# Destination rows taken at a block's end, and scatters first at an expert border, in a graph-attention and mixture-of-experts kernel

### What is the reference?

```python
x = x + gnn(layernorm(x), adj, adj)                  # 1354 nodes, 256 wide
x = x + ffn(layernorm(x))

def ffn(x):                                          # 16 experts, 4 for each token
    gate_out = x @ gate_w + routing_bias
    top_v, top_i = top_k(gate_out, 4)
    weights = softmax over the chosen 4, zero elsewhere
    out = swiglu(x, sw1, sw2, sw3)                   # the shared expert
    for e in range(16):
        out = out + swiglu(x, w1[e], w2[e], w3[e]) * weights[..., e:e + 1]
    return out

def swiglu(x, w1, w2, w3):                           # 256 -> 1365 -> 256
    a = x @ w1
    return a * sigmoid(a) * (x @ w2) @ w3
```

### What does the change do?

VectorE's wait for the landed scatters and its copies into `dest` and `wcol` move from the eighth step of a block to its end, behind the last `hl` and the low halves of the next rows. On GpSimd the low halves of pieces 7 and 8 no longer run before the first scatter of a border, but behind the first and the second scatter; both halves of pieces 9 and 10, which stood there, run behind the last scatter. For the first routed expert the order stays as it was.

```diff
+    LOW_EARLY = [j for j in LOW_POOL if j not in HIGH_POOL]
...
-        TAKE_META = 7
...
                 for q in range(size):
                     add_tile(q)
-                    if nxt is not None and q < len(HIGH_POOL):
-                        split_late(nxt, HIGH_POOL[q])
+                    if nxt is not None and q < len(LOW_EARLY):
+                        split_low(nxt, LOW_EARLY[q])
+                if nxt is not None:
+                    for j in HIGH_POOL:
+                        split_late(nxt, j)
...
             def expert(e, nxt):
...
-                if nxt is not None:
-                    split_early(nxt, pool.snap(block_no, min_val=NSH, max_val=NSH + MAX_ROUTED // 2))
                 kind_now = final_kind(pool, regs)
...
             def compute(g, t, size, e, nxt, regs=None):
...
-                    if e is not None and c == TAKE_META:
-
-                        dve.wait_ge(y_stored, 16 * (NSH + 1))
-
-                        dve.wait_ge(meta_read, g + (1 - NSH))
-                        dve.wait_ge(rows_moved, t * 16 + 16 * (SCATTERS - NT))
-                        dve.tensor_copy(dest[:, :], meta[:, :, 0])
-                        dve.tensor_copy(wcol[:, :], meta[:, :, bass.ds(e, 1)].rearrange("p q a -> p (q a)"))\
-                            .then_inc(meta_ready, 1)
                 low(NC - 1)
                 for k in range(KD):
                     low_xT(g + 1, k)
+                if e is not None:
+
+                    dve.wait_ge(y_stored, 16 * (NSH + 1))
+
+                    dve.wait_ge(meta_read, g + (1 - NSH))
+                    dve.wait_ge(rows_moved, t * 16 + 16 * (SCATTERS - NT))
+                    dve.tensor_copy(dest[:, :], meta[:, :, 0])
+                    dve.tensor_copy(wcol[:, :], meta[:, :, bass.ds(e, 1)].rearrange("p q a -> p (q a)"))\
+                        .then_inc(meta_ready, 1)
                 dve.wait_ge(down_done, g * NC + NC)
```

More of the change, by code:

```diff
@@ L461, in split_early @@
                 pool.sem_inc(piece_open, 1)
-                for j in LOW_POOL:
-                    if j not in HIGH_POOL:
-                        split_low(e, j)
+                for j in LOW_EARLY:
+                    split_low(e, j)
             def split_late(e, j):
```

### What does the profiler show before the change?

The page is one execution under the profiler, slowest core; times in us unless marked ns, Lnnn a source line. Parts: engine busy times, 40 slices in busy tenths (PEclk is TensorE's granted clock), DMA queues, the critical chain, the costliest instruction groups (busy, mean ns, idle before and its releaser), DMA issues. The chain is left out here.

```text
span 973.1 us, 19558 instructions
## 1 busy us (share of the span) xinstructions
PE 894.3 (92%) x6356; PEld 866.3 (89%) x6356; DVE 583.3 (60%) x1197; ACT 464.4 (48%) x927; POOL 300.9 (31%) x238
## 2 busy tenths in 40 slices
PE   4999998999998989999799989999989998999993
PEld 4888887999998989999799989999989998989983
DVE  6276779854355554457545666474657776756561
ACT  3465234333354444456445555454645555645541
POOL 4000121077303122115420654132055523442351
PEclk9999999999999999999999999999998999999997
DMA  9990224033135152134623567262464656654222
GB/s 343 296 235 1 98 78 142 34 109 114 56 84 156 33 145 61 28 90 127 188 55 88 150 164 201 42 170 56 113 164 125 202 147 169 188 138 130 62 35 68
DMA packets 62901, 118.91 MB, mean 122 GB/s; under 512 B 7072, under 2 KB 36136, under 8 KB 62832
## 3 DMA queue, kind: packets, MB, share of 16 engines
q1 hardware_dynamic: 42224, 94.75, 33.0%
q0 software_dynamic: 9968, 12.61, 7.5%
q10 hardware_dynamic: 10672, 11.09, 3.7%
HBM read 93.49 MB, written 26.32 MB: 123 GB/s over the span
## 5 line engine op out<-in xcount | busy, mean ns | idle before, releaser
L1232 PE MATMUL bank<-xTh,w_high 128*128 128x256 f32 (+4 forms) x1144 | 260.0, 309 | 31.6 <-issue 29.1
L1017 DVE TENSOR_TENSOR hl<-hid,hh 128x256 fp32r<-128x256 f32 (+3 forms) x286 | 173.2, 606 | 159.6 <-ACT hh L649 159.5
L452 POOL TENSOR_TENSOR w_low<-stage,w_high 128x768 fp32r<-128x768 f32 x72 | 128.9, 1799 | 439.6 <-DVE xTl L859 314.1
L1232 PE MATMUL bank<-xTh,w_low 128*128 128x256 f32 (+4 forms) x1144 | 252.8, 303 | 0.0
L1232 PE MATMUL bank<-xTl,w_high 128*128 128x256 f32 (+4 forms) x1144 | 251.3, 301 | 0.5 <-DVE xTl L859 0.5
L649 ACT ACTIVATE hh<-hid 128x256 fp32r<-128x256 f32 (+3 forms) x286 | 130.8, 457 | 228.3 <-DVE hid L1027 121.9
L1232 PEld LDWEIGHTS bank<-xTh,w_high 128*128 128x128 f32 (+1 forms) x1144 | 182.5, 189 | 37.1 <-issue 33.7
L1027 DVE TENSOR_TENSOR hid<-hid,bank 128x256 f32<-128x256 f32 (+3 forms) x286 | 134.2, 469 | 126.2 <-PE bank L1232 123.3
L1232 PEld LDWEIGHTS bank<-xTh,w_low 128*128 128x128 f32 (+1 forms) x1144 | 187.5, 189 | 0.5
L1232 PEld LDWEIGHTS bank<-xTl,w_high 128*128 128x128 f32 (+1 forms) x1144 | 186.5, 189 | 1.3 <-DVE xTl L859 0.9
L1243 PE MATMUL bank<-w_low,hh 128*128 128x256 f32 (+1 forms) x682 | 177.2, 285 | 0.0
(11 more groups left out here) (160 smaller groups left out, 655.1 us busy)
## 6 DMA issues: line engine op xcount, KB each, us to landing
stage<-in_w_ffn SPq DMA_DIRECT2D x170, 384.0 KB, 3.3
expert_inputs<-fill SPq DMA_DIRECT2D x19, 546.0 KB, 13.5
xg<-expert_inputs ACTq DMA_DIRECT2D x23, 409.5 KB, 4.9
adj_sb<-in_adjT SPq DMA_DIRECT2D x1, 7744.0 KB, 24.0
stage<-in_w_ffn SPq DMA_DIRECT2D x17, 304.0 KB, 2.9
out<-token_sums SPq DMA_DIRECT2D x1, 1354.0 KB, 5.8
token_sums<-ysb ACTq DMA_DIRECT2D x3, 384.0 KB, 3.0
token_sums<-ysb,dest POOLq DMA_INDIRECT x51
```

The lines of the kernel that those rows point to most:

```text
L452: pool.tensor_tensor(piece(WL, j), raw(e, j), piece(WH, j).bitcast(F32), ALU.subtract).then_inc(low_pool, 1)
L1017: dve.tensor_tensor(hl[0:r, c % 2, 0:n], hid[0:r, c % 2, 0:n], hh[0:r, c % 2, 0:n].bitcast(F32), ALU.subtract).then_inc(hl_ready, 1)
L1232: last = pe.matmul(ps[bank[c % 2]][0:r, 0:n], w[:, o:o + r], x[:, k, 0:n], start=(s == 0), stop=(s == len(terms) - 1))
```

### What were the times without the change?

| | |
|---|---|
| median of 3 runs | 976.61 us (976.24 to 982.36) |
| profiled execution | 975.16 us, span 973.1 us |
| TensorE busy | 894.3 us (92%) |
| VectorE busy | 583.3 us (60%) |
| ScalarE busy | 464.4 us (48%) |
| GpSimd busy | 300.9 us (31%) |
| mean granted TensorE clock | 0.976 |

### What did the forecast say?

TensorE, busy 92% of the span, was taken to bound the routed part: 976.6 - 12.3 (waits) - 7.7 (half clock) = 956.6 us, plus 1.5 us for GpSimd's new order, gave 958 us, range 952 to 967.

### Did it help?

Run time went down by 0.65%.

The kernel takes 970.68 us (median of 15 runs, 964.37 to 979.96) against 976.24 us of the kernel before (15 runs). The ratio is 0.9935, with a 95% interval of 0.9917 to 0.9952: about 6 us faster, where 18 us were forecast. One of the 15 runs after (979.96 us) fell in the chip's slow state, and the ratio leaves it out.

What follows compares the result with a forecast made beforehand.

Steps and rivals of the forecast that it cites:

- The stall goes away: VectorE's 22.6 us wait before the destination rows' copy disappears, winning TensorE's four large waits, about 12.3 us.
- Half clock behind the stalls costs 7.7 us, and that is won: After each stall TensorE ran at half clock; about 1.4, 1.7, 2.9 and 1.7 us, 7.7 us together, are won.
- GpSimd's new order costs 1.5 us in all, for a border or two where a piece is late: At borders the last two pieces are ready with little room but enough; 1.5 us added for a border or two missed.
- the sum without a price for GpSimd: Whole kernel: 976.6 us less 12.3 us of waits and 7.7 us of half clock gives 956.6 us.

### Why the forecast of 958 us was wrong

**The main cause.** The change has two parts: VectorE takes the destination rows at a block's end, and GpSimd has a new order at a border. The second takes back most of what the first wins. VectorE's part alone takes 961.6 us (ratio 0.9852 to the kernel before, which took 975.0 us in that series); both parts together take 970.7 us (ratio 0.9935, against 976.2 us in their own series). The 9 us between them, or 8 us by the ratios, come from GpSimd's low halves of pieces 7 and 8. They used to run in one stretch before the first scatter of a border, at 446.07 to 449.70 us at the border of 446 us, while VectorE read its inputs from PSUM or stood idle, but for one `hl` of 0.51 us at the very end. Now they run in the first steps of the next block, where VectorE makes `hl`, the low half of the hidden rows, from two inputs in SBUF, and it stands until GpSimd's instruction ends: `hl` of 128x256 took 871 ns in the mean instead of 629 ns, up to 2.45 us at that border. With these two low halves cut to 16 of 768 columns, and all else of the change in place, the kernel took 961.1 us (ratio 0.9853).

TensorE feels it only later. All of its nine waits for `hl`, 6.6 us together, stand behind GpSimd's work on pieces 9 and 10, and with 7 and 8 cut short only 0.2 us of them is left: delayed by 7 and 8, VectorE comes to these collisions without the lead that it has otherwise. The clock is not the cause: VectorE's part alone loses more to it (11.7 us) than the whole change (10.3 us).

The Trainium skill, page "SBUF — State Buffer", section "SBUF: two separate sides", says that a VectorE instruction with two SBUF inputs and a GpSimd instruction that reads SBUF exclude each other on a shared pair of ports for the whole instruction, and that whichever starts first blocks the other fully. The trace agrees on who collides with whom: the three long `hl` behind the border of 447 us end 0.29 to 0.30 us after GpSimd's instruction, and `hid`, with one input in PSUM, kept its 414 ns. It does not bear out that the first to start wins: at 457.35 us VectorE's split of a piece started 0.29 us before GpSimd's copy, and it was VectorE's that grew, from 0.95 to 2.51 us, while the copy took its usual 1.38 us. GpSimd's scatter of 456.63 us was still under way then, and spans on GpSimd are rough in these traces, so this stays open.

**The stall goes away: right.** The forecast took the four long waits of TensorE for `hl`, 12.3 us together, as won. They are gone. With VectorE's part alone no wait for `hl` is left after 350 us; the two small copies at the block's end cost nothing visible.

**Half clock behind the stalls costs 7.7 us, and that is won: right where it was read, too large as a term of the sum.** The four blocks in which VectorE stood still for the scatters lost 8.9 us to the clock before and nothing after, and with VectorE's part alone they got 18.9 us shorter (121.6 to 102.7 us). But stretches at the lower clock turned up in other blocks, at their starts: there the loss rose from 6.6 to 11.7 us with that part alone, and to 10.3 us with the whole change. The net over all blocks is 3.8 us with VectorE's part (15.5 to 11.7 us) instead of 7.7 us. With it, and with the 975.0 us of the kernel before in that series, the sum for that part reads 975.0 - 12.3 - 3.8 = 958.9 us, near the 961.6 us measured.

**GpSimd's new order costs 1.5 us in all, for a border or two where a piece is late: the step that failed.** The new order was examined for one thing, whether pieces 9 and 10 are ready in time. They are: the third scatter starts at 456.6 us instead of 461.8 us, and TensorE never waits for a piece. What was left out is the engine beside it. The forecast moved 3.6 us of GpSimd's arithmetic per border (4.8 us in their new place) into steps where VectorE makes `hl`, and gave this no price. It was to be seen in the trace of the kernel before, at the border of 446 us:

```profile
450.87 1.39 POOL L472 CAST w_high<-stage 128x768 fp32r<-128x768 f32 x1
450.89 1.65 DVE L1017 TENSOR_TENSOR hl<-hid,hh 128x256 fp32r<-128x256 f32 x1 [0.48 <-ACT hh L649]
...
455.38 0.42 DVE L1017 TENSOR_TENSOR hl<-hid,hh 128x256 fp32r<-128x256 f32 x1 [0.50 <-ACT hh L649]
```

The first `hl` ended 0.28 us after GpSimd's copy of a piece; the second, with GpSimd idle, took 0.42 us. Over 15 borders it cost 9 us in the medians. In the two profiled executions, 7.9 us apart, the blocks are 9.9 us longer: 7.7 us in the four that had stalls (110.4 against 102.7 us), 2.2 us in the others. TensorE's named waits for `hl` are 6.6 us of it; the rest stands in its busy time (590.9 against 587.2 us over the 21 blocks), and what it is was not traced.

So the sum without a price for GpSimd was 956.6 us and VectorE's part alone took 961.6 us, mostly for the clock; GpSimd's order added 9.1 us where 1.5 us were allowed, which gives the 970.7 us.

**What GpSimd's new order was good for.** Alone it took 971.6 us (ratio 0.9958). It too empties VectorE's wait, since the scatters land some 5 us earlier; the stall was thus removed twice, and its gain is there once, while the collisions are paid in full.

**What stays open.** How the 9 us divide between pieces 7 and 8 by themselves and the backlog that they give to the collisions with pieces 9 and 10 was not separated in time. The kernel with the low halves of 7 and 8 moved back before the scatters was meant to do that; it took 973.2 us, with a new wait of 5.0 us of TensorE for pieces 9 and 10. The lengthening of `hl` can be divided: added up over all long ones from 350 us on, it was about 35 us before, all beside pieces 9 and 10. With the whole change it is 53 us beside those and 21 us beside 7 and 8; with 7 and 8 cut short, 38 and 2 us. So most of the growth beside pieces 9 and 10 comes from 7 and 8 too. Why the moved low halves take 2.4 instead of 1.8 us was not tried. Why half clock falls on one block start and not on another is open too.

### What carries over to other kernels?

When work moves in time on one engine, look at what the engine that shares its access to memory does in the new place, not only at whether the moved work is ready in time; compare the mean of the same instruction by shape, and whether long ones end together with the neighbour's. If two parts of a change cure the same wait, try each alone: the cheaper cure should stay. Time at a lower clock behind a wait is not simply won with the wait; count it over the whole stretch.

### What was not expected of the hardware?

The exchange goes both ways. At 457.35 us VectorE's split of a piece took 2.51 us (0.95 us where GpSimd is idle) around GpSimd's copy that ended at 459.02 us, and GpSimd's next low half, begun at 459.11 us, took 2.42 us where one behind a copy takes 1.91 us elsewhere in the trace (2.42 to 2.44 us at four borders, 1.91 to 2.06 us at the eleven others). And the lower clock moved from behind the waits to four block starts (475, 568, 734 and 762 us) behind pauses of TensorE of 1.6 to 2.1 us; before the change the same four starts had pauses of 1.3 to 2.1 us and kept the full clock, while two others, at 595 and 855 us, lost it and keep it now.
